# Up products of a mixture of experts: three fp16 products, or one fp32 product

**Profiler page.** One profiled execution on the slowest core, in us unless ns is written; L12 is line 12 of the kernel. 1 busy time (PEld: TensorE's weight loads), 2 busy tenths in 40 slices (PEclk: granted clock), 3 DMA queues, 4 the chain that ended last, 5 costly groups with the idle time before them and its releaser, 6 DMA issues.

```text
span 8703.5 us, 306365 instructions
## 1 busy us (share of the span) xinstructions
PE 7363.5 (85%) x109333; PEld 4696.4 (54%) x109333; DVE 6226.3 (72%) x30668; ACT 5207.4 (60%) x15592; POOL 2730.0 (31%) x3800
## 2 busy tenths in 40 slices
PE   7888888788888843777777777778999999999999
PEld 4555555455555511444444444445666666666665
DVE  6777777677777755666666666666777777777776
ACT  5777777677777754444444444444555555565555
POOL 4555555455555500000000000001444444444443
PEclk9999999999999965555555555555777777777776
DMA  0000000000000034000000000000111111111111
GB/s 22 12 12 12 12 13 12 16 18 20 20 18 20 19 114 129 14 11 10 11 11 10 11 10 11 11 11 21 29 29 29 29 29 29 29 29 29 29 29 24
DMA packets 610241, 208.48 MB, mean 24 GB/s; under 512 B 426976, under 2 KB 609424, under 8 KB 609696
## 3 DMA queue, kind: packets, MB, share of 16 engines
q1 hardware_dynamic: 609824, 202.09, 9.3%
HBM read 98.30 MB, written 103.55 MB: 23 GB/s over the span
## 4 chain that ended last, share of the span: by engine, by line
PE 46%; DVE 7%; ACT 4%; issue 2%; DMA 0%; POOL 0%; SPq 0%; DVEq 0%; ACTq 0%; POOLq 0%
PE g_G L1072 33%; DVE g_pre_n L1380 5%; PE m_Y L1139 5%; PE m_A L1139 4%; ACT g_rz L1249 4%; PE m_U L1139 3%; DVE g_zh L1386 2%; PE m_W L1139 1%; DVE m_hm L1484 0%; ACT m_hg L1312 0%; DVE g_zh L1389 0%; DVE g_zh L1387 0%; PE m_B L1139 0%; DMA g_ident<-consts 0%; DMA m_rv<-hist 0%
## 5 line engine op out<-in xcount | busy, mean ns | idle before, releaser
L1072 PE MATMUL g_G<-g_zh,g_wz 128*128 128x16 f16 (+1 forms) x28503 | 1626.3, 182 | 642.6 <-DVE g_zh L1386 605.7
L1072 PEld LDWEIGHTS g_G<-g_zh,g_wz 128*128 128x128 f16 x28503 | 1271.2, 107 | 1471.5 <-DVE g_zh L1386 1273.4
L1249 ACT ACTIVATE g_rz<-g_G 128x32 f32<-128x32 f32 x3168 | 631.5, 199 | 2318.9 <-PE g_G L1072 2318.9
L1072 PE MATMUL g_G<-g_zn,g_wh 128*128 128x16 f16 (+1 forms) x28503 | 1590.4, 180 | 0.1
L1380 DVE TENSOR_TENSOR_SCAN g_pre_n<-g_rz,g_G 128x32 f32<-128x32 f32 x3168 | 698.8, 221 | 1233.7 <-ACT g_rz L1249 1181.1
L1072 PEld LDWEIGHTS g_G<-g_zn,g_wh 128*128 128x128 f16 x28503 | 1175.9, 104 | 153.1 <-DVE g_zn L1391 0.2
L484 POOL TENSOR_TENSOR s<-s,mx 128x784 f32<-128x784 f32 x512 | 865.8, 1691 | 944.4 <-DVE mx L568 915.8
L1251 ACT ACTIVATE g_omz<-g_rz,g_half_s 128x16 f32<-128x16 f32 x3168 | 974.7, 308 | 103.3
L1554 POOL TENSOR_TENSOR m_dif<-m_fw,m_rv 128x256 f32<-128x256 f32 x99 | 71.5, 722 | 3047.1 <-DVE g_h L1397 3047.0
L1072 PE MATMUL g_G<-g_x,g_wi 128*128 128x128 f16 x3564 | 932.4, 315 | 0.0
L491 POOL TENSOR_TENSOR pn<-ex,rc 128x784 f32<-128x784 f32 x512 | 770.4, 1505 | 467.8 <-DVE rc L576 467.8
(11 more groups left out here) (234 smaller groups left out, 13766.5 us busy)
## 6 DMA issues: line engine op xcount, KB each, us to landing
hist<-g_h SPq DMA_DIRECT2D x396, 64.0 KB, 2.0
m_res<-resid SPq DMA_DIRECT2D x198, 64.0 KB, 1.9
m_rv<-hist SPq DMA_DIRECT2D x396, 32.0 KB, 2.1
m_fw<-hist SPq DMA_DIRECT2D x396, 32.0 KB, 2.0
out<-m_y SPq DMA_DIRECT2D x198, 64.0 KB, 1.6
tok<-xo SPq DMA_DIRECT2D x64, 196.0 KB, 2.0
b_x<-tok SPq DMA_DIRECT2D x56, 224.0 KB, 3.1
resid<-b_res SPq DMA_DIRECT2D x56, 224.0 KB, 2.0
```

The costliest lines, as they stand in the source:

```text
L1072: return nc.tensor.matmul(dst, a, b, start=start, stop=True, skip_group_check=True)
L1249: A(rz[:, :, :, 1], RZ[u][:, :, j, :], ACT.Tanh, scale=0.5 * unscale).then_inc(rz_ready, 1)
```

**Starting point.**

- median of 3 runs: 8719.31 us
- profiled execution, own time: 8705.27 us
- span of the profile: 8703.5 us
- TensorE matmul busy: 7363.5 us (85%), 109333 instructions
- VectorE busy: 6226.3 us (72%)
- ScalarE busy: 5207.4 us (60%)
- GpSimd busy: 2730.0 us (31%), 3800 instructions
- mean granted TensorE clock: 0.742

**Reference program.**

```python
logits = tokens @ router_w.T                    # tokens: (N, 64), 8 experts
probs = jax.nn.softmax(logits, axis=-1)
rw, re = jax.lax.top_k(probs, 2)
rw = rw / jnp.maximum(rw.sum(-1, keepdims=True), 1e-12)
combine = jnp.zeros((N, 8)).at[jnp.arange(N)[:, None], re].set(rw)
out = tokens
for e in range(8):
    h = jax.nn.gelu(tokens @ w1[e] + b1[e], approximate=False)   # the up product, 64 -> 64
    y = h @ w2[e] + b2[e]                                         # the down product
    out = out + combine[:, e:e + 1] * y
```

**Patch.** The up product takes the fp32 weights and the fp32 normalized tokens, one product for each half of the partitions in place of three. The fp16 copies of weights and tokens are gone, and with them two GpSimd operations for each tile (the fp16 rounding and the remainder). GpSimd's remaining normalizing operation takes over the wait for the up products of the tile two before, since the buffer it writes is now read by them; waits on the two removed operations become waits on this one.

```diff
-        w_up1, w_up2 = mb("w_up1", [128, NP, 2, C], F16), mb("w_up2", [128, NP, 2, C], F16)
-        xn1, xn2 = ([mb(f"{k}{u}", [128, 2 * IT * HB], F16) for u in (0, 1)] for k in ("xn1_", "xn2_"))
 ...
                         if p == 0:
-                            pe.wait_ge(on["halved"], n + 1)
+                            pe.wait_ge(on["normed"], n + 1)
                             pe.wait_ge(on["comb_split"], n + 1)
 ...
-                        for k, (w, v) in enumerate(((w_up1, xn1), (w_up2, xn1), (w_up1, xn2))):
-                            for a in (0, 1):
-                                last = mm(U[a][:, 0:TW], w[half[a], p].rearrange("p e c -> p (e c)"), v[par][half[a], :],
-                                          start=k == 0, stop=k == 2)
+                        for a in (0, 1):
+                            last = mm(U[a][:, 0:TW], w_up[half[a], p].rearrange("p e c -> p (e c)"), xn[par][half[a], :])
                         last.then_inc(on["up_done"], 1)
 ...
                         pool.wait_ge(on["based"], n - 1)
-                    after(i, j)
-                    P.tensor_tensor(xn[par][:], cen[:], rs[:], ALU.mult).then_inc(on["normed"], 1)
-                n = due(i, AT_NORM + 1, j)
-                if n is not None:
-                    par = parity(AT_NORM + 1, odd)
                     if not (isinstance(n, int) and n < 2):
                         pool.wait_ge(on["up_done"], (n - 1) * NP)
                     after(i, j)
-                    P.tensor_tensor(xn1[par][:], cen[:], rs[:], ALU.mult).then_inc(on["rounded"], 1)
-                n = due(i, AT_NORM + 2, j)
-                if n is not None:
-                    par = parity(AT_NORM + 2, odd)
-                    pool.wait_ge(on["normed"], n + 1)
-                    pool.wait_ge(on["rounded"], n + 1)
-                    after(i, j)
-                    P.tensor_tensor(xn2[par][:], xn[par][:], xn1[par][:], ALU.subtract).then_inc(on["halved"], 1)
+                    P.tensor_tensor(xn[par][:], cen[:], rs[:], ALU.mult).then_inc(on["normed"], 1)
```

More of the change, by code:

```diff
@@ L930, in recur @@
         shifted, loaded, stored = sem("m_shifted"), sem("m_loaded"), sem("m_stored")
-        names = ("gate_done gated differ added parted blended mixed summed centered squared cen_kept var_ready var_kept var_scaled guessed newton widened rstd_ready rstd_kept normed rounded halved based routed "
+        names = ("gate_done gated differ added parted blended mixed summed centered squared cen_kept var_ready var_kept var_scaled guessed newton widened rstd_ready rstd_kept normed based routed "
                  "logits_kept beat_ready beat_upper leads ranks_4 ranks_2 rank_ready chosen_ready kept sum_4 sum_2 kept_sum less_other shared comb_part comb_ready comb_t "
@@ L1272, in mixture @@
                     if not (isinstance(n, int) and n == 0):
-                        act.wait_ge(on["rounded"], n)
+                        act.wait_ge(on["normed"], n)
                         act.wait_ge(on["comb_t"], n)
@@ L1410, in prepare @@
                 V.tensor_scalar(flat(w_dn[:]), flat(w_dn[:]), YSCALE, None, ALU.mult)
-                w_flat = [w[:].rearrange("p n e c -> p (n e c)") for w in (w_up, w_up1, w_up2)]
-                V.tensor_scalar(w_flat[0], w_flat[0], WSCALE, None, ALU.mult)
+                w_flat = w_up[:].rearrange("p n e c -> p (n e c)")
+                V.tensor_scalar(w_flat, w_flat, WSCALE, None, ALU.mult)
                 V.tensor_scalar(mv[:, MV_GB:MV_GB + 1], mv[:, MV_GB:MV_GB + 1], 0.5, None, ALU.mult)
@@ L1423, in prepare @@
                                                0.5 / HSCALE, None, ALU.mult)
-                    V.tensor_copy(bw1[r:r + 2 * NE], bw[:])
-                V.tensor_copy(w_flat[1], w_flat[0]).then_inc(ready, 1)
+                    last = V.tensor_copy(bw1[r:r + 2 * NE], bw[:])
+                last.then_inc(ready, 1)
                 dve.wait_ge(ready, 3)
                 for r in (0, 32):
-                    V.tensor_tensor(bw2[r:r + 2 * NE], bw[:], bw1[0:2 * NE], ALU.subtract)
-                V.tensor_tensor(w_flat[2], w_flat[0], w_flat[1], ALU.subtract).then_inc(ready, 1)
+                    last = V.tensor_tensor(bw2[r:r + 2 * NE], bw[:], bw1[0:2 * NE], ALU.subtract)
+                last.then_inc(ready, 1)
             def mixture(i, odd, j):
```

**Predicted.** The prediction took TensorE to set the pace (busy 2468 of 2500 us): 0.90 us per tile over 99 tiles is 89 us, less about a tenth for absorbing waits, so 8719 + 80 = 8799 us, range 8715 to 8895.

**Effect.** New time over old: 1.0123, so slower.

The changed kernel took 8824.93 us (median of 4 runs, 8821.29 to 8831.12) against 8720.01 us (4 runs, 8711.42 to 8726.1) for the kernel before on the same chip: a ratio of 1.0123, 95% interval 1.0111 to 1.0136, or 105 us more.

The account below looks back on a forecast made before the run.

Parts of the forecast that it names:

- so I credit nothing for them: Removing two GpSimd operations gains nothing: GpSimd is busy 1016 of 2500 us and they run steps before their consumers.
- The row that the forecast used for VectorE's operand: Fast step: next recurrence operand ready at 7515.27 us (7515.05 + 0.22), about when TensorE comes to it.
- The price of the product: Up product as two fp32 matmuls, priced from the down products: 0.30 us more slow, 0.15 us more fast.
- Nothing hides this: The added product time shows fully, even in fast steps: 0.90 us per tile, 89 us over 99 tiles.
- The rival: Denser TensorE work holds the clock at 1.00: net gain 0.98 us per tile, about 8622 us; faster by over 0.2%: 0.15.
- The forecast's other fear: Up products: fp32 row halves might not overlap as the down products' column halves do; then near 9000 us.

**Why the prediction was right in its number and wrong in its cause.**

The forecast was 8799 us, slower; measured were 8825 us, a ratio of 1.0123. Sign and size were near, and that was luck: the whole forecast rested on the dearer fp32 product, which by itself costs 18 us. A wait that it did not look at costs 49 us by itself, and the rest comes only where both are there. (Steps 0 to 15 below are the 16 recurrence steps of one iteration, which has the work of one tile; the up products of the four expert pairs stand ahead of the ends of steps 0, 4, 8 and 12. Slow means a granted clock of 0.50, 1.2 GHz, and fast one of 1.00, 2.4 GHz.)

**The main cause is a wait that moved; the dearer product costs much only together with it.** The change gives GpSimd's remaining normalizing operation the wait for the up products of an older tile, and those end in the same step. The operation, which used to start when VectorE had ended a step, now starts some 0.9 us after the last of these products starts, in the middle of VectorE's next step. It reads two tensors of SBUF for 0.74 us, and the VectorE operation that comes behind it takes 0.71 us in place of 0.17; TensorE stands idle for 0.47 us, 88 times in the 2500 us looked at. With that operation put one step later, and nothing else altered, the changed kernel took 1.0009 times the kernel before instead of 1.0123: 1.14%, or about 99 of the 105 us. With the wait alone added to the kernel before, fp16 products kept, it took 1.0052 times as long, and with the fp32 products alone 1.0020 times. So the two do not add: by themselves they come to 0.72%, together to 1.23%, and the wait without the products makes less than half of the loss. The Trainium skill, "SBUF — State Buffer", section "Who interferes with whom", says that a VectorE instruction with two SBUF inputs contends with a GpSimd instruction that reads SBUF. The Trainium skill, "SBUF — State Buffer", section "Summary: rules for kernel authors", says that the second of the two to issue is blocked until the first has finished. The traces agree with both: the held operation has two SBUF inputs, starts 0.06 us after GpSimd's and ends 0.03 us after it.

**The step that failed** is the sentence that GpSimd is busy for only 1016 of 2500 us and that its operations run steps before their consumers, "so I credit nothing for them". It looked at who waits for the result and not at when the operation runs and what runs beside it. The moved wait stood in the diff. The row that the forecast used for VectorE's operand (0.22 us, ready at 7515.27 us) was itself a sign: this operation's median is 0.15 us, and here it ends 0.03 us after GpSimd's normalizing operation (started at 7514.52 us, 0.72 us long), which held it.

**The price of the product came out near in its sum, and yet it is not in the time.** The forecast took it from the down products, 0.30 us slow and 0.15 us fast for a pair, 0.90 us a tile. The records say 0.41 and 0.20 us. In the kernel with the norm one step later the steps show 0.40 us and 0.39 us for the two slow pairs, 0.13 us for the third and nothing for the fourth, 0.92 us: too small a price for the slow pairs and too large a one for the fast pairs cancelled. (Step 0 counts here by its slow tiles, 2.19 to 2.59 us.) But the same kernel's tile is 27.31 us long, where the kernel before has 27.30: the steps 7 and 15 fell by 0.47 and 0.36 us, as the granted clock over the steps went from 0.713 to 0.750. "Nothing hides this" failed in the fast steps, which hid more than half of the 0.40 us that the records of their two pairs add, and above all through the clock. With the fp32 products alone put into the kernel before, it took 18 us more and not 89.

**The rival was the right mechanism.** The forecast's strongest way to the other side was that denser TensorE work holds the clock up. It did, in every kernel with more work and no collision: 0.75 with a fourth fp16 product added to each up product, 0.75 and 0.76 with the fp32 products. It gave back the price, and no more than that; a stage that is fast throughout, and 8622 us, were not seen. The rival's sum also left out the other products of the slow steps, such as the spread of the routing weights (0.63 us slow, 0.38 us fast).

**Why the collision costs twice its length in the changed kernel.** There it adds 0.54 us to its own step (1.53 to 2.07), about 53 us over 99 tiles, and 1.09 us to the tile. The other half goes with the clock: with TensorE idle in each tile it is 0.705 over the steps and not 0.750, and steps 7 and 15 take 1.72 and 1.82 us and not 1.53 and 1.59. In the two steps right behind the idle time the granted clock is 0.87 and 0.78, where it is 1.00 in both with the norm one step later (1.00 and 0.73 in the kernel before). With four unused matmuls put into the idle time the collision remained (2.08 us), those two steps had 1.00 again, and the clock over the steps rose to 0.783; the kernel came to 1.0046 from 1.0123, so 0.77% of it hung on how much TensorE did, and not on the length of the chain. Whether the gap or the amount of work decides was not told apart. With the wait alone, in the kernel with fp16 products, the collision adds 0.44 us to its step and 0.50 us to the tile, hardly more than its length, though the clock fell there too (to 0.74 and 0.53 in the two steps behind, and from 0.713 to 0.693 over the steps): what the steps 0, 14 and 15 lost, step 7 gave back (2.00 to 1.73 us). Why the fall of the clock costs so much more beside fp32 products was not shown.

**Halves of the array.** The forecast's other fear, that the fp32 row halves would run one after the other, did not come true: a pair of fp32 up products took 1.23 us slow and a pair of down products, which share the array by columns, 1.12 us.

**What to carry to other kernels.**

When a change hangs a wait on another instruction, ask what the waiting engine will then run beside, not only whether its result is still in time: here a GpSimd operation that reads two SBUF tensors held a VectorE operation with two SBUF inputs to its own end in every tile, so a start that was tied to VectorE's idle time was worth keeping. Where TensorE's granted clock moved between its two levels, the price of more TensorE work and the price of a gap could not be summed from durations at either level, nor from two changes made one at a time (0.52% and 0.20%, but 1.23% together); compare the clock of the whole stage first. And a time that comes out as forecast is not yet a cause: here one term was given back by the clock and another was missing, and an experiment that changed a single number showed it.

**What the runs showed of the hardware that was not expected.**

Useless matmuls made a kernel faster: four of 256 columns in each tile, 8825 to 8758 us by medians, 0.77% by the ratios to the kernel before measured beside each.

A tile takes the same time in three kernels with different work on TensorE: 27.30 us before, 27.30 with a fourth fp16 product, 27.31 with fp32 products and the norm later. What differs is the granted clock: 0.713, 0.751 and 0.750. Why the tile comes out alike to 0.01 us was not shown.

The exclusion between GpSimd and VectorE is there, at small size, in the kernel before too. In the steps that have GpSimd's first two norm operations, VectorE's first product of the state and the gate, which also reads two SBUF tensors, takes 0.22 to 0.23 us, 182 times out of 182 between 6100 and 8600 us, and ends 0.03 us after GpSimd's; where GpSimd is idle it takes 0.15 us, 703 times out of 703.
